# Writing out TensorE's later blocks, and reordering two stretches around the expert lists

**Trace summary.** The page is one execution under the profiler, slowest core; times in us unless marked ns, Lnnn a source line. Parts: engine busy times, 40 slices in busy tenths (PEclk is TensorE's granted clock), DMA queues, the critical chain, the costliest instruction groups (busy, mean ns, idle before and its releaser), DMA issues.

```text
span 2504.8 us, 35463 instructions
## 1 busy us (share of the span) xinstructions
PE 2430.5 (97%) x12113; PEld 2104.3 (84%) x12113; DVE 1623.4 (65%) x1689; ACT 1307.4 (52%) x1435; POOL 677.7 (27%) x523
## 2 busy tenths in 40 slices
PE   7999899999999999999999999999999999999997
PEld 6888778888888788888888888888878888888886
DVE  7776798666666565666566665656655676666663
ACT  5566323554555554566445564545654466545554
POOL 3221122222322232222223222322232332322321
PEclk9999999999999999999999999999999999999998
DMA  8786755796669966689676797666976779866686
GB/s 279 261 308 211 231 202 190 251 301 227 219 203 290 297 205 207 228 268 304 207 231 206 252 308 237 215 216 237 307 233 211 231 230 300 264 235 227 210 278 164
DMA packets 143631, 606.27 MB, mean 242 GB/s; under 512 B 20592, under 2 KB 20656, under 8 KB 143024
## 3 DMA queue, kind: packets, MB, share of 16 engines
q1 hardware_dynamic: 116304, 518.91, 58.0%
q0 software_dynamic: 27232, 86.00, 16.2%
HBM read 520.89 MB, written 100.70 MB: 248 GB/s over the span
## 4 chain that ended last, share of the span: by engine, by line
PE 83%; DVE 8%; ACT 3%; DMA 3%; issue 2%; SPq 0%; POOL 0%; ACTq 0%; DVEq 0%; POOLq 0%
PE psA L1560 17%; PE psA L1561 16%; PE psA L1562 16%; PE psH L1560 6%; PE psH L1562 6%; PE psH L1561 6%; PE psY L1560 3%; PE psY L1562 3%; PE psY L1561 3%; DVE ew_lo L1167 3%; ACT ew_hi L770 2%; PE psX L1673 2%; DMA ew_raw<-ew_dram 2%; PE psY L1592 2%; DVE pw_lo L1162 1%
## 5 line engine op out<-in xcount | busy, mean ns | idle before, releaser
L1167 DVE TENSOR_TENSOR ew_lo<-ew_raw,ew_hi 128x1536 fp32r<-128x1536 f32 x384 | 694.4, 1817 | 343.6 <-ACT ew_hi L770 332.3
L770 ACT ACTIVATE ew_hi<-ew_raw 128x1536 fp32r<-128x1536 f32 x384 | 568.3, 1483 | 151.4 <-DMA ew_raw<-ew_dram 81.3
L1560 PE MATMUL psA<-xT_hi,pw_hi 128*128 128x512 f32 (+1 forms) x1544 | 614.2, 398 | 23.8 <-issue 19.1
L1561 PE MATMUL psA<-xT_lo,pw_hi 128*128 128x512 f32 (+1 forms) x1544 | 604.9, 392 | 0.0
L1562 PE MATMUL psA<-xT_hi,pw_lo 128*128 128x512 f32 (+1 forms) x1544 | 604.3, 391 | 0.0
L764 ACT ACTIVATE pw_hi<-pw_raw 128x1024 fp32r<-128x1024 f32 x254 | 266.3, 1057 | 639.6 <-PE psA L1562 612.8
L1162 DVE TENSOR_TENSOR pw_lo<-pw_raw,pw_hi 128x1024 fp32r<-128x1024 f32 x256 | 316.6, 1244 | 128.1 <-ACT pw_hi L764 122.5
L1560 PEld LDWEIGHTS psA<-xT_hi,pw_hi 128*128 128x128 f32 x1544 | 292.9, 190 | 84.4 <-issue 27.3
L1560 PE MATMUL psH<-ew_hi,gT_hi 128*128 128x384 f32 x1024 | 346.4, 338 | 6.6 <-DVE ew_lo L1167 4.3
L1562 PEld LDWEIGHTS psA<-xT_hi,pw_lo 128*128 128x128 f32 x1544 | 292.6, 189 | 62.8
L1562 PE MATMUL psH<-ew_hi,gT_lo 128*128 128x384 f32 x1024 | 343.9, 336 | 0.0
(11 more groups left out here) (168 smaller groups left out, 3160.8 us busy)
## 6 DMA issues: line engine op xcount, KB each, us to landing
ew_raw<-ew_dram SPq DMA_DIRECT2D x384, 768.0 KB, 7.5
pw_raw<-proj_w_dram SPq DMA_DIRECT2D x256, 512.0 KB, 4.9
xn_scratch<-xt SPq DMA_DIRECT2D x33, 512.0 KB, 4.5
xt<-x_dram SPq DMA_DIRECT2D x32, 512.0 KB, 5.9
out_dram<-x_dram SPq DMA_DIRECT2D x32, 512.0 KB, 5.8
out_dram<-ot POOLq DMA_DIRECT2D x32, 512.0 KB, 9.4
xn<-xn_turned SPq DMA_DIRECT2D x29, 512.0 KB, 4.1
xn_turned<-xraw SPq DMA_DIRECT2D x28, 512.0 KB, 5.2
```

The costliest lines, as they stand in the source:

```text
L770: act.activation(ew_hi[:, c % 3, :], ew_raw[:, c % 3, :], ACT.Copy).then_inc(s_ewhi, 1)
L1167: dve.tensor_tensor(ew_lo[:, c % 3, :], ew_raw[:, c % 3, :], ew_hi[:, c % 3, :].bitcast(F32), ALU.subtract).then_inc(s_ewlo, 1)
L1560: pe.matmul(dst, l_hi, r_hi_, start=first, stop=False)
L1561: pe.matmul(dst, l_hi, r_lo_, start=False, stop=False)
```

**Old kernel.**

| what | before |
|---|---|
| time, median of 3 runs | 2508.21 us (2506.32 to 2509.13) |
| profiled execution: its time, and its span in the trace | 2506.46 us, 2504.8 us |
| TensorE matmuls busy (PE) | 2430.5 us, 97% of the span |
| TensorE weight loads busy (PEld) | 2104.3 us, 84% |
| VectorE (DVE) | 1623.4 us, 65% |
| ScalarE (ACT) | 1307.4 us, 52% |
| GpSimd (POOL) | 677.7 us, 27% |
| mean granted TensorE clock | 0.989 of full speed |

**Task.**

```python
xn = layernorm(x)
# branch 1: 1024 x 1024 weights, scan over the tokens of a batch row
q, v = xn @ Wq, xn @ Wv
states[t] = lam * states[t - 1] + v[t]          # lam = sigmoid(beta), one per head
y = layernorm(q * states) * ln_g + ln_b
y = (y * silu(xn @ Wg)) @ Wo
# branch 2: 4096 tokens as rows, 8 of 64 experts each, the first 128 tokens of an expert's list are kept
probs = softmax(xn @ router_w.T);  wts, idx = top_k(probs, 8);  wts /= wts.sum()
h = silu(xg @ w1[e].T) * (xg @ v1[e].T)         # xg: the tokens gathered for expert e, F = 384
out[tokens] += wts * (h @ w2[e])
return x + y + out
```

**Patch.** Three things. TensorE's blocks 2 to 7 are written one behind the other, where blocks 2 to 6 were a loop; the two loops inside a block stay, and the other engines keep `phases`. Around the first expert ScalarE makes the first three rounded pieces while the gate projection runs, behind a wait for the end of the lists; VectorE makes the first low piece in the last step of that projection, and both engines handle `gT` ahead of `xT`. At the end of block 0 the last router logits and their eight largest are taken ahead of the next tokens.

```diff
--- before.py
+++ after.py
@@ -902,9 +902,10 @@
                 elif mm == 2:
                     for w in range(2):
                         proj_hi(None, w, (NPJ + w) // 2, n2(0, 1, 1) + 1)
+                if mm == 0:
+                    logits_lo(NB - 1)
                 take_xT(0, mm)
                 if mm == 0:
-                    logits_lo(NB - 1)
                     exp_of(NB - 1)
                 elif mm == 1:
                     out_weights(3)
@@ -925,6 +926,9 @@
                 gate(1, m)
                 if m == KC - 2:
                     ahead(1, 3 * KC + 1, pw2_hi)
+                    act.wait_ge(s_ext, LISTED)
+                    for c in range(3):
+                        piece_hi(0, c, used=False)
                 if m == 1:
                     rows6(1)
                 if m == 2:
@@ -934,10 +938,8 @@
             for w in range(2):
                 proj_hi(None, w, half2(1, 1), ng(1, KC - 2 + w) + 1)
             z_hi_of(1, KC - 1)
-            for c in range(3):
-                piece_hi(0, c, used=False)
+            gT_hi_of(0)
             take_xT(1, 0)
-            gT_hi_of(0)
             piece_hi(0, 3)
             out_copy(1, 0)
             hidden_part(0, c0=4)
@@ -1369,10 +1371,11 @@
                 if mm < 3:
                     for w in range(2):
                         proj_lo(n2(0, (1, 2, 4)[mm], w), w, out_room((1, 2, 1)[mm]))
-                xT_lo_of(0, mm)
                 if mm == 0:
                     take_logits(NB - 1)
                     top8_of(NB - 1)
+                xT_lo_of(0, mm)
+                if mm == 0:
                     weights_of(NB - 1)
                 elif mm == 1:
                     for w in range(2):
@@ -1424,6 +1427,7 @@
                     own(3)
                     dve.tensor_tensor(idx[:, 0:experts], kb[:, 0:experts], kc[:, 0:experts],
                                       ALU.add).then_inc(s_ix, 2)
+                    piece_lo(0, 0)
                 if m == 2:
                     shift_in(1, 0)
                 if m >= 2:
@@ -1445,10 +1449,10 @@
             proj_lo(n2(1, 1, 1), 1)
             lo_z7(1)
 
-            for c in range(3):
+            for c in range(1, 3):
                 piece_lo(0, c)
+            gT_lo_of(0)
             xT_lo_of(1, 0)
-            gT_lo_of(0)
             hidden_part(0)
 
             def run_out(j, e, i, last):
@@ -1817,7 +1821,7 @@
             for i in range(1, 4):
                 run_out(1, i - 1, i // 2, i % 2)
 
-            def run(j, e0, last):
+            def run(j, e0):
                 wait_alone(pe, s_xlo, 4 * j)
 
                 def vq(mm):
@@ -1868,7 +1872,8 @@
                     for u in range(2):
                         run_out(j, e0 + 6 + 2 * h + u, h, u)
 
-            phases(pe, run)
+            for j in range(2, NB):
+                run(j, first_expert(j))
             hidden_turn(experts - 1)
             output_mm(experts - 1)
 
```

**After the run.** Run time went down by 1.3%.

| what | before | after |
|---|---|---|
| time, median of 4 runs | 2508.67 us (2506.32 to 2511.24) | 2475.94 us (2474.17 to 2477.79) |
| profiled execution: its time, and its span | 2506.46 us, 2504.8 us | 2477.67 us, 2476.0 us |
| matmuls busy | 2430.5 us, 97% | 2421.0 us, 98% |
| mean granted TensorE clock | 0.989 | 0.994 |

The kernel became faster by 32.7 us: the ratio is 0.9869, with a 95% interval of 0.9852 to 0.9886. 2475.94 us lies in the forecast range.

A forecast was written before the change was run, and what follows sets the result against it. The prediction took TensorE, busy for 97% of the span, to set the end. Its terms, 26 us for jumps, 7 for the last list and 3 for the first expert, sum to 36 us from 2508.2: 2472 us, range 2464 to 2484.

The forecast's parts named there:

- The jumps: Loop over TensorE's later blocks: four jumps back cost 6 to 7 us each; written out, 26 us gone.
- The remark beside it: On TensorE, busy for 97% of the span: most of its recorded waits lie where the change acts.
- The inner loops: Small loops inside six blocks: straight-line code makes jumps cost 4.5 us each, adding 108 us, near 2580 us; slower: chance 0.03.
- The last list: End of block 0: mask made in VectorE's idle time, TensorE's 6.6 us wait and half clock behind it vanish: 7 us.
- The first expert: At the first expert: TensorE's 2.3 us wait for gT_lo is covered, with some clock: 3 us.

**Why the prediction was nearly right, and which term was off.**

The kernel became faster by 32.7 us (2508.67 to 2475.94 us), and the main cause is that TensorE no longer jumps back from the end of a block to its head: written out alone, blocks 2 to 7 bring 27.3 us (2483.7 us against 2511.04 us), and 5 to 6 us are left for the two reorderings, by the difference.

- The jumps. The forecast was 26 us: four gaps of 4.3 to 4.8 us, in which TensorE waited for nothing that the profile shows, and a stretch of half clock behind each. This was right: over the four blocks the time is 27.2 us less, 6.8 us a jump, of which 4.5 us are the gap and 2.3 us the restart at 1.2 GHz, where matmuls come every 0.43 us and not every 0.23 us. The reason for reading it so, that the one step between later blocks which was already written out had no gap, held at all five entries. The remark beside it, that most of TensorE's recorded waits lie where the change acts, was too high: it is 27 of 60 us, and the router's start alone has 14.2 us. No term of the sum hangs on it.
- Why a jump stops the engine. In each gap one packet of 16 KB moves on the queue of TensorE's instructions, and two more follow within 12.5 us, where straight code has one in about 25 us. It is not the work on a block number in a register: with the blocks in three turns of two, all with such numbers, only the two blocks reached by a jump had a gap, at 6.5 us each with the restart, and the others were entered at full rate. The Trainium skill, "Runtime: NRT & Kernel Launch", section "Instruction fetch mechanics", states that a taken branch to a target outside the held code forces a transfer of the target page before execution goes on, and that code is loaded in blocks of 16 KiB. The packets of this case agree, with 0.98 MB in 60 packets and one in each gap. What is shown is that the jump costs the 4.5 us; that loading the code is the reason rests on this coincidence. The packet starts 1.0 to 1.5 us into the gap and moves for about 1 us; what fills the 2.2 to 2.4 us between its end and TensorE's next matmul is not shown.
- The inner loops. The forecast's way to a slower time was that the jumps of the two small loops inside a block cost 4.5 us each once the code is straight. They cost nothing visible before or after: from 580 to 700 us in the kernel before, which holds the last three turns of the first small loop, no packet of the instruction queue moves. A turn of that loop lasts 36 us, a turn of the outer loop about 325 us; why the short one costs nothing was not measured.
- The last list. The forecast was 7 us, with a remark that VectorE, nearly full in the list rounds, might keep some. This is the step that failed, by its size. The wait of 6.6 us for the mask did go, and TensorE ran on at full clock; but at 281 us it then waited 2.1 us for weights that had just landed, at the start of the next block 2.7 us for the next tokens, and its clock fell there in turn (10 matmuls fewer in 13 us). Alone this part brought 2 to 7 us by the timed interval and 2 to 4 us by the traces. The cause is mostly VectorE: sixteen rounds of 4.6 us fill it until 398 us, and it is busy for 97 of the 98 us from 300 us on in either order. TensorE was 8.7 us ahead at its 1500th matmul and 2.3 us at its 1700th, at 325 us. With the rounds cut to an eighth of the keys, the reordering put TensorE's work 6.5 us ahead and kept it there. The rest is a chain of transfers, two loads of weights and one of tokens, which leaves waits of 1.5 and 1.8 us even then.
- The first expert. The forecast was 3 us. Alone this part has VectorE reach block 2 at 546.51 us in place of 548.28 and 550.65 us, and the wait of 2.3 us is gone; over the hundred matmuls there TensorE takes 22.0 us in place of 24.0 to 25.4 us. This was right as far as the traces resolve it.

In sum 26 + 7 + 3 = 36 us was forecast, and 27 + 2 to 4 + 3 us stand behind the 32.7 us. This split goes by the traces: the medians of the three parts alone are 27.3, 4.4 and 5.1 us, 36.8 in sum, with intervals of 5 to 8 us each.

**What to carry to other kernels.**

An engine at 97% that pauses for "issue" at the heads of a long loop is losing time to the jump itself: here 6.5 to 6.8 us each with the clock behind it, and writing the loop out returned all of it, while short loops within cost nothing that could be seen. A wait that is taken away is worth what the next bound leaves: before adding its length to a sum, look which engine is full right behind it, since a VectorE that is busy for 12.64 of 13 us, with a chain of transfers beside it, left 2 to 4 us of a gain of 9 us within one block. A row that each block has once tells such pieces apart to within some 2 to 3 us, where the timed intervals of about 5 us do not.

**What was not expected of the hardware.**

That a jump back costs more than its gap was forecast, and came so: 4.5 us of standstill bring 2.3 us more at the lower clock. How long that clock stays was not: the first matmul after a gap took 0.70 and 0.79 us in the trace at the first two jumps, and the following ones came every 0.43 us, up to 10 us behind the jump in one case (1187.5 us). And the loading of code is visible from outside, in the row of an instruction queue: 70, 65 and 60 packets for four, two and no jumps.
